# Ranking stage of a graph network kernel: two chains of running counts, transposed marks from compared rows, one product for both base parts

## The chip, the cores and the metric

The kernel runs on one core of one Trainium2 chip. The metric is the device time of one execution in microseconds (us). An edge list of 200,000 edges and 6,250 nodes comes in, and everything, the sorting of the edges too, is done in one launch.

## The reference

Four graph layers run one after another over the same edges `src`, `dst`. Cut to what the edges are used for:

```python
a = segment_sum(transformed[etypes, src], dst)              # layer 0, four steps, then a GRU cell
h_prime = segment_sum(attention[:, None] * h[src], dst)     # layer 1, softmax over each source node
dst_emb = segment_sum(h[src], dst)                          # layer 2
seg_sum, seg_max, cnt = ...(edge_attr, src)                 # layer 3, by source node, then two dense layers
```

The kernel turns these gathers and sums into dense products with a count matrix (which source meets which destination how often). To build it, each edge must first be put into its place. Node number n is written as a high part n >> 7 (49 values) and a low part n & 127 (128 values). Each edge gets two ranks: its place among the edges of its (high source, high destination) pair, and its place by source node. A rank is the start of the edge's group, plus the number of edges of the group in earlier units, plus the number of those ahead of it in its own unit. The order inside a group is that of the edges.

## The kernel before, in words

The edges lie as 128 partitions by EC = 1568 columns. A **unit** is BT = 8 columns, so there are NBT = 196 units.

- **Load stage** (lines 177 to 244): edge numbers are loaded and split; `sF` and `dF` hold the high parts, `lF` the low part of the source, all in f32.
- **Count stage** (lines 247 to 468): for each unit `marks` (lines 172 to 174) writes one-hot marks on DVE: `S` (49 wide, of `sF`) and `M` (49 + 128 = MW = 177 wide, of `dF` and `lF`). PE sums S^T M over the 8 columns (`counted`), ACT stores the sum as row u of `hist`. At its end `base` (49 x 177, int32) holds the starts of all groups.
- **Ranking stage** (lines 473 to 691): for each unit, the marks again, in a ring of four buffers, written two units ahead. PE transposes the eight columns of `S` (L519, `turned`), ACT copies them to SBUF twice, as `sT` and, times 1024, as `sK` (L582, L583). `equal` (L524) is sT^T sT, which tells which edges of a column share a high source part; DVE masks it with the triangle `tri` into `Gm` (L610, `earlier`): the earlier edges of the same column. A PSUM bank `psH` holds the running count: it starts from the low ten bits of `base` (L534), and column by column S^T M is added (L540); after each, ACT copies it out as `pre` (L590) and PE waits for that copy before it adds the next column. So the columns of a unit form one chain PE, ACT, PE, ACT. The look-up of column j sums three products into `psQ`: sT with `pre` (L542), sK with the high bits of `base` (L543) and Gm with M (L545). DVE reads two numbers an edge out of `psQ` (L625, L627, `read`), adds the unit's counts to `base` (L654), splits it anew (L614 to L617, `based`), and makes addresses of the numbers (L636 to L644, `placed`). GpSimd writes each column's 128 payloads to their addresses in DRAM by an indirect DMA (L685): eight a unit, waiting for two units at a time.
- Then the **count matrix stage** from line 694 on (from about 3003 us), which reads `rec_d`, and the layers.

The order of the work on each engine is written out by hand. DVE's order in one unit n (`batch`) is: read the first half, marks of unit n + 2, `base` and its split for n + 1, `Gm` for n + 1, read the second half, addresses of n. PE's is: transposes for n + 1, then (once `Gm` of n is there) columns 0 to 3, `equal` for n + 1, columns 4 to 7. DVE reuses an address buffer after four units, once the scatters from it have landed (`s_sc`). SP has no work in this stage but `keys_d` at its start and `pos_d` at its end.

The few lines that set the pace of the scatters:

```python
for c in range(2):
    pool.wait_ge(s_pos[2 * c], i + 1)
    pool.wait_ge(s_pos[2 * c + 1], i + 1)
    pool.sem_inc(s_tick, 1)
    for b in (2 * c, 2 * c + 1):
        for j in range(BT):
            pool.indirect_dma_start(rec_d, ...posS[b][:, j:j + 1]..., payS[b][:, j:j + 1], None).then_inc(s_sc[b], 16)
```

## Time and profile before

| | us |
|---|---|
| median of 3 runs (lowest, highest) | 12895.67 (12892.86, 12899.3) |
| the profiled execution, own time | 12896.18 |
| its span, first to last instruction | 12894.7 |
| first instruction of the count stage on DVE | 161.5 |
| first of the ranking stage on DVE | 724.1 |
| first scatter, start of the last scatter | 757.7, 2996.2 |
| first instruction of the next stage on DVE | 3003.2 |
| time of TensorE's clock, mean granted over the span | 0.839 |

The profile is of one execution. PE is TensorE's matmuls, PEld its weight loads, DVE VectorE, ACT ScalarE, POOL GpSimd, SP SyncE, and a name with q is the queue of that engine. Times in a row are us from the span's start, or ns where a group's mean is given. Duration and spacing of instructions differ: an instruction starts before the last one has fully drained, so costs of a sequence are taken from start to start.

### The profile page before, as it was taken

The page shows a single profiled execution, that of the slowest core. Times are in us where ns is not written, and L with a number is a line of the kernel's source. Part 1 is how long each engine was busy: PE and PEld are TensorE (multiplying, and loading weights), DVE is VectorE, ACT ScalarE, POOL GpSimd, SP SyncE. Part 2 cuts the span into 40 slices and gives each one's busy share as a digit, 9 for nine tenths or more (in the row PEclk, how much of TensorE's full clock was granted, in tenths as well). Part 3 has the DMA queues.
Part 4 walks back from the last instruction along what each step waited for, and adds up shares of the span by engine and source line. Part 5 has one row for each costly group of instructions (what it writes and reads, how often), then busy time and mean ns, then how long its engine had stood idle before and what let it go on. Part 6 is the DMA issues. An engine that isn't in the chain of part 4 may idle for free. (4 is left out here: it accounts for less than half of the span.)

```text
span 12894.7 us, 236425 instructions
## 1 busy us (share of the span) xinstructions
PE 10246.1 (79%) x63003; PEld 5092.4 (39%) x63003; DVE 7645.9 (59%) x21231; ACT 4719.9 (37%) x8572; POOL 6485.6 (50%) x8415
## 2 busy tenths in 40 slices
PE   3578888886777777777698988998899999956668
PEld 2333333332222222222364445665666665511113
DVE  5967777776777777777557775000110156589960
ACT  2323333335777777777520001000100100057740
POOL 0047777776666666666448885677467300000020
PEclk9965555557999889998899999999899999966679
DMA  2000000003444444444359997998599699833349
GB/s 59 0 3 0 0 0 0 0 0 112 160 159 160 159 159 159 158 160 158 134 204 389 387 388 263 353 369 313 217 375 370 229 414 405 361 130 150 150 189 385
DMA packets 933769, 2508.65 MB, mean 195 GB/s; under 512 B 251366, under 2 KB 748416, under 8 KB 824745
## 3 DMA queue, kind: packets, MB, share of 16 engines
q1 hardware_dynamic: 661034, 2096.56, 42.9%
q0 software_dynamic: 272192, 404.52, 9.4%
q8 instruction: 382, 6.26, 0.2%
q14 instruction: 161, 1.32, 0.0%
HBM read 1712.99 MB, written 794.56 MB: 194 GB/s over the span
## 5 line engine op out<-in xcount | busy, mean ns | idle before, releaser
L1341 PE MATMUL ps_all<-C,H 128*64 128x512 f16 x28812 | 3363.4, 383 | 96.8 <-issue 52.5
L800 POOL DMA_DIRECT2D cnt_d<-R x3984 | 2181.4, 548 | 1125.6 <-ACT R L759 609.5
L759 ACT ACTIVATE R<-ps_all 128x512 f16<-128x512 f32 x3984 | 2366.1, 597 | 971.9 <-DMA cnt_d<-R 693.0
L1341 PEld LDWEIGHTS ps_all<-C,H 128*64 128x64 bf16 x28812 | 1915.4, 110 | 1430.5 <-issue 225.7
L685 POOL DMA_INDIRECT rec_d<-payS,posS x1568 | 1607.7, 1025 | 1224.4 <-issue 622.3
L986 POOL DMA_INDIRECT srt_d<-row,plS x1568 | 1958.4, 1249 | 496.7 <-issue 464.6
L781 PE MATMUL ps_all<-R,Dw 128*128 128x512 f16 x3984 | 1481.4, 423 | 802.3 <-ACT R L759 784.5
L777 PE MATMUL ps_all<-Kw,Sw 128*128 128x512 f16 x3984 | 1179.0, 424 | 122.3 <-DVE Kw L743 59.4
L738 DVE TENSOR_TENSOR Sw<-ioH,slT 128x512 f16<-128x512 f16 x996 | 688.8, 692 | 938.0 <-PE ps_all L781 929.5
L781 PEld LDWEIGHTS ps_all<-R,Dw 128*128 128x128 f16 x3984 | 411.3, 103 | 1933.9 <-ACT R L759 1710.3
L743 DVE TENSOR_SCALAR Kw<-ioH,kkT 128x512 f16<-128x512 f16 x3984 | 1136.7, 348 | 0.0
L590 ACT ACTIVATE pre<-ps_all 49x177 f16<-49x177 f32 x1372 | 433.7, 316 | 1473.4 <-PE ps_all L540 1473.4
L1436 ACT ACTIVATE RT<-ps_all,gb 64x256 f32<-64x256 f32 (+1 forms) x100 | 46.4, 464 | 1861.3 <-PE ps_all L1371 1861.3
L740 DVE TENSOR_TENSOR Dw<-idH,smT 128x512 f16<-128x512 f16 x996 | 681.1, 684 | 0.0
L1982 POOL DMA_INDIRECT sg<-seg_d,endI x49 | 58.1, 1186 | 1208.3 <-POOLq L91 1193.6
L625 DVE SCALAR_TENSOR_TENSOR pq<-ps_all,M 128x49 f32<-128x49 f32 x1568 | 312.8, 199 | 566.7 <-PE ps_all L545 566.7
L777 PEld LDWEIGHTS ps_all<-Kw,Sw 128*128 128x128 f16 x3984 | 417.8, 105 | 581.2 <-issue 297.5
L540 PE MATMUL ps_all<-M,S 128*49 128x177 bf16 x1372 | 476.0, 347 | 158.4 <-ACT pre L590 158.4
L1925 PE MATMUL ps_all<-ad,ones 3*128 3x384 bf16 (+1 forms) x686 | 320.1, 467 | 341.2 <-ACT ps_all L1895 340.4
L543 PE MATMUL ps_all<-hi,sK 49*128 49x177 f16 x1568 | 551.2, 352 | 0.0
L545 PE MATMUL ps_all<-M,Gm 128*128 128x177 bf16 x1568 | 513.5, 328 | 0.0
L427 PE MATMUL ps_all<-M,S 128*49 128x177 bf16 x1568 | 271.4, 354 | 301.5 <-DVE M L174 301.5
(425 smaller groups left out, 14553.4 us busy)
## 6 DMA issues: line engine op xcount, KB each, us to landing
C<-cnt_d SPq DMA_DIRECT2D x1408, 896.0 KB, 12.1
C<-csum_d SPq DMA_DIRECT2D x98, 3136.0 KB, 15.4
cnt_d<-R SPq DMA_DIRECT2D x3984, 64.0 KB, 1.8
cnt_d<-R POOLq DMA_DIRECT2D x3984, 64.0 KB, 1.8
csum_d<-cs SPq DMA_DIRECT2D x168, 896.0 KB
seg_d<-res POOLq DMA_DIRECT2D x32, 1568.0 KB, 12.7
slab<-srt_d POOLq DMA_DIRECT2D x32, 808.5 KB, 18.1
rec_d<-payS,posS POOLq DMA_INDIRECT x1568, 2.1
```

Of the source, the lines that this page charges most:

```text
L543: pe.matmul(column(j), sK[h][:, j, :], hi16[h][:, :], start=False, stop=False, skip_group_check=True)
L545: mm = pe.matmul(column(j), Gm[h][:, j, :], M[b][:, j, :], start=False, stop=True, skip_group_check=True)
L685: pool.indirect_dma_start(rec_d, bass.IndirectOffsetOnAxis(posS[b][:, j:j + 1], 0), payS[b][:, j:j + 1], None).then_inc(s_sc[b], 16)
L738: dve.tensor_tensor(Sw[h][:, :, :], across(ioH[:, 0:P], STR), slV[:, :, bass.ds(w, 1)].broadcast_to((P, STR, P)), ALU.is_equal).then_inc(s ...
L740: dve.tensor_tensor(Dw[h][:, :, :], across(idH[:, :], STR), smV[:, :, bass.ds(w, 1)].broadcast_to((P, STR, P)), ALU.mult).then_inc(s_sd[h], 1)
L743: dve.tensor_scalar(Kw[q][h][:, :], ioH[:, :], kkT[:, bass.ds(i * 4 + (q * SW + u), 1)], None, ALU.is_equal).then_inc(s_mk[q], 1)
L759: act.activation(R[q][u][:, :], ps[q][u % 2], ACT.Copy).then_inc(s_ev[q], 1)
L777: pe.matmul(ps[q][h], Sw[h][:, q, :], Kw[q][h][:, :], start=True, stop=False)
L781: pe.matmul(ps[q][h], Dw[h][:, q, :], R[q][(u + 3) % 4][:, :], start=False, stop=True).then_inc(s_mm[q], 1)
L800: eng.dma_start(cnt_d[half][bass.ds(to[q][u], HP, step=QP), :], R[q][u][half:P:2, :]).then_inc(done[q * 4 + u], 16)
L986: pool.indirect_dma_start(srt_d, bass.IndirectOffsetOnAxis(self.plS[k][:, j:j + 1], 0), self.row[k][:, j, :], None).then_inc(self.s_pl[k], 16)
L1341: mm = pe.matmul(acc[u % 2][d * D:(d + 1) * D, :], Hc[:, s, m * D:(m + 1) * D], C[b][:, k, d, :], start=s == 0 and m == 0, stop=s == NB - ...
```

## The change

The ranking stage is written anew in four places, and a small part is added to the count stage.

1. `psH` becomes two banks. Both begin from `base` (`based`, L561). Bank 0 takes columns 0, 1, 2 one by one; bank 1 takes columns 0 to 3 at once, then 4, 5 and 6. ACT copies `pre` 1, 4, 2, 5, 3, 6, 7 in that order, each into a buffer of its own.
2. `turned`, `copied`, `sK` go. In the count stage PE transposes `sF` itself (13 products, L447), ACT copies the result as bf16 rows to `rowS` (4 copies, L484), SP stores it in `row_d` (DRAM). In the ranking stage SP reads a unit's row of 8 x 128 numbers back, to 113 partitions at once, into a ring `rk` of four (L533), and DVE compares it with the partition's number and multiplies (L650): partitions 0 to 48 of `sT` hold the transposed marks, partitions 64 to 112 the same times 2048.
3. `lohi` holds the low eleven bits of `base` on partitions 0 to 48 and the high bits on 64 to 112, so one product of 113 rows looks up both. `base` is kept 1024 too high, and `less` takes 1024 off the low bits.
4. PE's order in a unit changes, and it no longer waits for `Gm` before the first counts.

```diff
+                    sp.wait_ge(s_rc, 4)
+                    rows = row_d.rearrange("(b c p) -> c b p", c=P, p=P)
+                    sp.dma_start(rows[:, 0:RB - 1, :], rowS[:, 0:RB - 1, :]).then_inc(s_rd, 16)
+                    sp.dma_start(rows[0:EC - (RB - 1) * P, RB - 1, :], rowS[0:EC - (RB - 1) * P, RB - 1, :]).then_inc(s_rd, 16)
+                    sp.wait_ge(s_rd, 32)
...
-                    dve.tensor_scalar(base[:, 0:NB], G[:, 0:NB], float(P), None, ALU.mult)
-                    dve.tensor_copy(base[:, NB:MW], st2[:, :]).then_inc(s_G, 1)
+                    dve.tensor_scalar(base[:, 0:NB], G[:, 0:NB], float(P), 1024.0, ALU.mult, ALU.add)
+                    dve.tensor_scalar(base[:, NB:MW], st2[:, :], 1024.0, None, ALU.add).then_inc(s_G, 1)
+                    link(dve.tensor_scalar(isHi[:, :], six[0:KB, :], float(D), None, ALU.is_ge))
+                    dve.scalar_tensor_tensor(lane[:, :], isHi[:, :], -float(D), six[0:KB, :], ALU.mult, ALU.add)
+                    dve.tensor_scalar(times[:, :], isHi[:, :], 2047.0, 1.0, ALU.mult, ALU.add)
+                    dve.tensor_scalar(less[:, :], isHi[:, :], -1024.0, 1024.0, ALU.mult, ALU.add)
...
+                    for b in range(RB):
+                        n = min(P, EC - b * P)
+                        mm = pe.transpose(bank(3 + b // 4)[0:n, b % 4 * P:(b % 4 + 1) * P], sF[:, b * P:b * P + n], ident[:, :])
...
+                    def rows(u, b):
+                        sp.dma_start(rk[b][:, :].rearrange("p (a e) -> p a e", a=1),
+                                     row_d.rearrange("(a u e) -> a u e", a=1, e=BT * P)[:, bass.ds(u, 1), :].broadcast_to(
+                                         (KB, 1, BT * P))).then_inc(s_rk[b], 16)
+                    for b in range(4):
+                        rows(b, b)
+                    with sp.Fori(1, NBT // 4) as i:
+                        for b in range(4):
+                            sp.wait_ge(s_sT, i * 4 + (b - 3))
+                            sp.sem_inc(s_tick, 1)
+                            rows(i * 4 + b, b)
...
+                        pe.wait_ge(s_mk[b], i + 1)
+                        pe.wait_ge(s_b, n + 1)
+                        if later(i, 1) or b:
+                            pe.wait_ge(s_pa, n * 3)
+                            pe.wait_ge(s_pb, n * 4)
+                        pe.sem_inc(s_tick, 1)
+                        based(0, h)
+                        tallied(0, b, 0).then_inc(s_ha, 1)
+                        based(1, h)
+                        for j in range(4):
+                            mm = tallied(1, b, j)
+                        mm.then_inc(s_hb, 1)
                         pe.wait_ge(s_Gm, n + 1)
                         if later(i, 1) or b:
                             pe.wait_ge(s_prod, n * 2 - 1)
-                        looked(i, b, h, 0)
+                        looked(b, h, 0)
+                        pe.wait_ge(s_pa, n * 3 + 1)
+                        tallied(0, b, 1).then_inc(s_ha, 1)
+                        looked(b, h, 1)
+                        pe.wait_ge(s_pb, n * 4 + 1)
+                        tallied(1, b, 4).then_inc(s_hb, 1)
...
+                        for k, j in ((0, 1), (1, 4), (0, 2), (1, 5), (0, 3), (1, 6), (1, 7)):
...
+                            act.activation(pre[j][:, :], psH[k], ACT.Copy).then_inc((s_pa, s_pb)[k], 1)
...
+                    def marked(i, b):
+                        marks(dve, b, i * (4 * BT) + b * BT).then_inc(s_mk[b], 1)
+                        dve.wait_ge(s_rk[b], i * 16 + 16)
+                        dve.tensor_scalar(sT[b][:, :, :].rearrange("p k e -> p (k e)"), rk[b][:, :], lane[:, 0:1], times[:, 0:1],
+                                          ALU.is_equal, ALU.mult).then_inc(s_sT, 1)
...
-                        dve.tensor_scalar(part[0][:, :], base[:, :], 1023, None, ALU.bitwise_and)
-                        link(dve.tensor_scalar(part[1][:, :], base[:, :], 10, None, ALU.arith_shift_right))
-                        dve.tensor_copy(lo16[h][:, :], part[0][:, :])
-                        dve.tensor_copy(hi16[h][:, :], part[1][:, :]).then_inc(s_b, 1)
+                        dve.tensor_scalar(part[0:NB, :], base[:, :], 2047, None, ALU.bitwise_and)
+                        link(dve.tensor_scalar(part[D:KB, :], base[:, :], 11, None, ALU.arith_shift_right))
+                        dve.tensor_scalar(lohi[h][:, :], part[:, :], less[:, 0:1], None, ALU.subtract).then_inc(s_b, 1)
```

How this moves PE's instructions in the ranking stage. Before, the end of a unit and the begin of the next (`M_19`, `S_17` are the marks of unit 0, `M_20`, `S_18` those of unit 1):

```order
L545 MATMUL ps_all<-M_19,Gm_75 128x177
L542 MATMUL ps_all<-pre_84,sT_71 128x177
L543 MATMUL ps_all<-hi_81,sK_73 128x177
L545 MATMUL ps_all<-M_19,Gm_75 128x177
L519 MATMUL ps_all<-identb,S_93 49x128 x8
L534 MATMUL ps_all<-lo_80,identb 49x177
L540 MATMUL ps_all<-M_20,S_18 49x177
L542 MATMUL ps_all<-lo_80,sT_72 128x177
L543 MATMUL ps_all<-hi_82,sK_74 128x177
L545 MATMUL ps_all<-M_20,Gm_76 128x177
```

After, at the same place:

```order
L568 MATMUL ps_all<-pre_95,sT_80 128x177
L570 MATMUL ps_all<-M_19,Gm_84 128x177
L561 MATMUL ps_all<-lohi_88,identb 113x177
L564 MATMUL ps_all<-M_20,S_18 49x177
L561 MATMUL ps_all<-lohi_88,identb 113x177
L564 MATMUL ps_all<-M_20,S_18 49x177 x4
L568 MATMUL ps_all<-lohi_88,sT_81 128x177
L570 MATMUL ps_all<-M_20,Gm_85 128x177
L564 MATMUL ps_all<-M_20,S_18 49x177
L568 MATMUL ps_all<-pre_89,sT_81 128x177
L570 MATMUL ps_all<-M_20,Gm_85 128x177
```

A unit had 48 products (8 transposes, 8 for `equal`, 1 + 7 for the counts, 24 for the look-ups) and now has 36 (8 for `equal`, 2 + 10, 16). Seven of them stand ahead of the wait for `Gm` where one product and eight transposes of the next unit had stood around it.

DVE between the two readings of a unit, in the changed kernel (`rk` is the row read back, `part` and `lohi` the split base):

```order
L176 TENSOR_TENSOR S_104<-iota,sF 128x392
L177 TENSOR_TENSOR M_106<-iota,dF 128x8x49
L178 TENSOR_TENSOR M_106<-iota,lF 128x8x128
L650 TENSOR_SCALAR sT_82<-rk_78,lane,times 113x1024
L696 TENSOR_TENSOR base<-base,hist 49x177
L658 TENSOR_SCALAR part<-base 49x177
L659 TENSOR_SCALAR part<-base 49x177
L660 TENSOR_SCALAR lohi_88<-part,less 113x177
L654 TENSOR_TENSOR Gm_85<-ps_all,tri 128x1024
```

The compare L650 is new, and one conversion of the split is gone. GpSimd's rows are the same as before, eight indirect DMAs a unit.

## Rows read from the trace of the kernel before

**Rows 1.** Busy time by window: the count stage and the ranking stage.

```profile
core 0: us, PE busy (x) PEld busy (x) DVE busy (x) ACT busy (x) POOL busy (x), PEclk, DMA share, GB/s
500.00:600.00 100.00, 48.46 (x280) 36.80 (x280) 97.94 (x104) 34.27 (x54) 0.00 (x0) 1.00 0.00 0
1000.00:1500.00 500.00, 419.89 (x2099) 190.01 (x2097) 362.57 (x2105) 169.63 (x391) 356.44 (x349) 0.50 0.02 0
```

**Rows 2.** Groups by line and shape, 1000 to 2500 us, ranking stage.

```profile
line engine op names shapes xcount | busy us, mean ns | idle before us <-releasers
L685 POOL DMA_INDIRECT rec_d<-payS,posS x1047 | 1074.6, 1026 | 426.3 <-issue 419.9 <-DVE payS L644 6.4
...
L534 PE MATMUL ps_all<-lo,identb 49*49 49x177 f16 x131 | 41.3, 315 | 134.6 <-DVE Gm L610 134.6
```

**Rows 3.** Timeline of one unit, 999.9 to 1011.4 us, DVE's and PE's turning points.

```profile
999.91 0.21 DVE L625 SCALAR_TENSOR_TENSOR pq<-ps_all,M 128x49 f32<-128x49 f32 x1 [2.92 <-PE ps_all L545]
...
1001.28 0.56 DVE L172 TENSOR_TENSOR S<-iota,sF 128x392 bf16<-128x392 f32 x1
...
1002.24 1.22 DVE L174 TENSOR_TENSOR M<-iota,lF 128x1024 bf16<-128x1024 f32 x1
...
1003.37 0.33 DVE L654 TENSOR_TENSOR base<-base,hist 49x177 int32<-49x177 int32 x1
...
1003.61 0.32 PE L542 MATMUL ps_all<-pre,sT 49*128 49x177 f16 x1
...
1004.28 1.05 PE L519 MATMUL ps_all<-identb,S 128*49 128x128 bf16 x8
...
1004.67 1.21 DVE L610 TENSOR_TENSOR Gm<-ps_all,tri 128x1024 bf16<-128x1024 f32 x1
...
1005.81 0.19 DVE L625 SCALAR_TENSOR_TENSOR pq<-ps_all,M 128x49 f32<-128x49 f32 x1
...
1006.33 0.32 PE L534 MATMUL ps_all<-lo,identb 49*49 49x177 f16 x1 [1.00 <-DVE Gm L610]
...
1007.27 0.17 DVE L636 CAST rI<-rr 128x8 int32<-128x8 f32 x1
...
1008.26 0.17 DVE L644 COPY payS<-payI 128x8 int32 x1
...
1011.35 0.21 DVE L625 SCALAR_TENSOR_TENSOR pq<-ps_all,M 128x49 f32<-128x49 f32 x1 [2.92 <-PE ps_all L545]
```

**Rows 4.** Timeline of GpSimd's scatters: start, duration, idle time before.

```profile
1009.21 0.97 POOL L685 DMA_INDIRECT rec_d<-payS,posS  x1 [2.12 <-issue]
...
1014.42 1.30 POOL L685 DMA_INDIRECT rec_d<-payS,posS  x1 [0.30 <-issue]
...
1032.18 0.96 POOL L685 DMA_INDIRECT rec_d<-payS,posS  x1 [2.14 <-issue]
...
1057.86 0.97 POOL L685 DMA_INDIRECT rec_d<-payS,posS  x1 [1.83 <-issue]
...
1071.07 1.98 POOL L685 DMA_INDIRECT rec_d<-payS,posS  x1 [0.30 <-issue]
```

**Rows 5.** DVE's timeline beside the scatter that starts at 1014.42 us.

```profile
1013.67 1.22 DVE L174 TENSOR_TENSOR M<-iota,lF 128x1024 bf16<-128x1024 f32 x1
```

**Rows 6.** The scatter's line over the whole span.

```profile
L685 POOL DMA_INDIRECT rec_d<-payS,posS x1568: 962/967/2035, 757.7 to 2996.2; - x196
```

**Rows 7.** DVE's tensor-scalar instruction on f16, next stage.

```profile
L743 DVE TENSOR_SCALAR Kw<-ioH,kkT x3984: 332/346/420, 3028.4 to 6302.0; 128x512 f16<-128x512 f16 x200
```

**Rows 8.** Timeline of the start of the ranking stage.

```profile
724.10 0.34 SPq L504 DMA_DIRECT2D keys_d<-srcF  x1
...
731.27 1.22 DVE L610 TENSOR_TENSOR Gm<-ps_all,tri 128x1024 bf16<-128x1024 f32 x1 [2.10 <-PE ps_all L524]
```

**Rows 9.** Issue to landing of `keys_d`, from its line L504.

```profile
DMA to landing us min/median/max: 3.8/3.8/3.8
```

**Rows 10.** DMA issues of the page: a load of SP (KB, us to landing).

```profile
C<-cnt_d SPq DMA_DIRECT2D x56, 448.0 KB, 5.3
```

More of the change, by code:

```diff
@@ L167, in build @@
             hist = sb(rank, "hist", [NB, NBT, MW], F16)
+            lane, times, less = (sb(rank, n, [KB, 1]) for n in ("lane", "times", "less"))
             def marks(dve, h, at):
@@ L458, in _ @@
                 def _(act):
+                    for k in range(4):
+                        act.wait_ge(s_rt, k + 1)
+                        n = 4 if k < 3 else 1
+                        m = P if k < 3 else EC - 12 * P
+                        act.activation(rowS[0:m, k * 4:k * 4 + n, :],
+                                       bank(3 + k)[0:m, 0:n * P].rearrange("p (b e) -> p b e", e=P), ACT.Copy).then_inc(s_rc, 1)
                     with act.Fori(0, NBT // 2) as i:
@@ L476, in build @@
                 s_sc = dma_sems(*(f"c_scattered{k}" for k in range(4)))
[L477 to L481 removed]
+                s_rk = sems(ph, *(f"c_rows{k}" for k in range(4)))
+                (s_tick, s_v, s_b, s_sT, s_G, s_Gm, s_pa, s_pb, s_ha, s_hb, s_Q, s_prod) = sems(
+                    ph, *("c_" + n for n in ("tick", "dve", "base", "turned", "equal", "earlier", "counts0", "counts1",
+                                             "counted0", "counted1", "looked", "read")))
+                rk = [sb(ph, f"rk{k}", [KB, BT * P], BF16) for k in range(4)]
+                sT = [sb(ph, f"sT{k}", [KB, BT, P], BF16) for k in range(4)]
                 Gm = [sb(ph, f"Gm{h}", [P, BT, P], BF16) for h in range(2)]
[L483 to L486 removed]
+                part = sb(ph, "part", [KB, MW], I32)
+                lohi = [sb(ph, f"lohi{h}", [KB, MW], F16) for h in range(2)]
+                pre = [None] + [sb(ph, f"pre{j}", [KB, MW], F16) for j in range(1, BT)]
                 pq = [sb(ph, f"pq{h}", [P, 4, MW]) for h in range(2)]
@@ L516, in _, with equal @@
                 def _(pe):
-                    def turned(m):
+                    def equal(b):
                         for j in range(BT):
-                            mm = pe.transpose(psT[0:NB, j, :], S[m][:, j, :], identb[:, :])
-                        mm.then_inc(s_T, 1)
-                    def equal(h):
-                        for j in range(BT):
-                            mm = pe.matmul(psG[:, j, :], sT[h][:, j, :], sT[h][:, j, :], start=True, stop=True)
-                        mm.then_inc(s_G, 1)
@@ new lines, in equal, with based, tallied @@
+                            mm = pe.matmul(psG[:, j, :], sT[b][0:NB, j, :], sT[b][0:NB, j, :], start=True, stop=True)
+                        mm.then_inc(s_G, 1)
+                    def based(k, h):
+                        pe.matmul(psH[k], identb[0:KB, 0:KB], lohi[h][:, :], start=True, stop=True)
+                    def tallied(k, b, j):
+                        return pe.matmul(psH[k][0:NB, :], S[b][:, j, :], M[b][:, j, :], start=False, stop=True,
+                                         skip_group_check=True)
@@ L549, in batch, with looked @@
+                    def looked(b, h, j):
+                        pe.matmul(column(j), sT[b][:, j, :], (pre[j] if j else lohi[h])[:, :], start=True, stop=False,
+                                  skip_group_check=True)
+                        return pe.matmul(column(j), Gm[h][:, j, :], M[b][:, j, :], start=False, stop=True,
+                                         skip_group_check=True)
                     def batch(i, b, final):
@@ L660, in _ @@
                     based(0)
-                    for h in range(2):
-                        marks(dve, h, h * BT).then_inc(s_mk[h], 1)
+                    for b in range(2):
+                        marked(0, b)
                     dve.wait_ge(s_G, 1)
```

94 lines of the change are left out of this document (33 added, 61 removed).

## The prediction

> **What bounds the kernel now.** I read the busy time by window first, since the change touches one stage. In [rows 1] the count stage has DVE busy 98 us of 100: its two marks buffers set the pace, and PE's clock is granted in full (1.00). In the ranking stage no engine is full, and the clock is 0.50, so PE runs at 1.2 GHz. The stage's scatters run from 757.7 us to 2996.2 + 0.97 us [rows 6]: 2239.5 us for 196 units, 11.43 us a unit. This is 17% of the execution, and all that can be won lies in it.
>
> The timeline of one unit [rows 3] shows a loop of PE and DVE. The reader is to see two waits. PE's first product of a unit waits 1.00 us for `Gm` (L610); DVE's first reading (L625) waits 2.92 us for the look-ups of the first four columns. Between them: DVE works 6.4 us from the first reading to the end of `Gm` (999.91 to 1006.3), then PE and ACT need 5.0 us for the first half (1006.33 to 1011.35). 6.4 + 5.0 = 11.4, the period. The groups confirm it: 134.6 us of waiting for `Gm` over 131 units, 1.03 each [rows 2].
>
> Then GpSimd, which the page calls half busy. In [rows 4] almost every scatter starts 0.30 us after the last one has ended. Only after sixteen of them, a pair of units, comes a real wait (2.12, 2.14). So GpSimd is close behind: from [rows 2] a scatter takes 1.026 us busy and 426.3/1047 = 0.407 us idle. Of the idle time 0.304 is the constant gap (printed as 0.30 or 0.31), which leaves 0.103 x 8 = **0.82 us of true waiting a unit**. The bare need is 8 x (0.967 + 0.304) = 10.17 us a unit, with the duration most scatters have [rows 4, 6]; the mean of 1.026 adds 8 x 0.059 = 0.47. The row at 1057.86 (1.83) waits for no new unit: it is the second scatter of a pair. Sixteen such rows stand in the stage, one in 12 units, 1.53/12 = 0.13 us a unit, and I leave that stall in place. GpSimd's own period today is thus 10.17 + 0.47 + 0.13 = 10.77 us, against 11.43 now. Whatever PE, ACT and DVE gain, at most about 0.7 us a unit comes out unless scatters get cheaper, and nothing in the change touches them.
>
> **The change, part by part.**
>
> *PE and ACT.* 48 products a unit become 36, and ACT no longer copies the transposed marks. The old order spends 0.22 us a product in a look-up (three products from 1003.61 to 1004.28 [rows 3]). At 0.24 us, to allow for changes of weight shape, the new path from the split of `base` to the end of column 3 is 18 products: 7 counts, 8 look-ups, 3 more counts, 4.3 us, and 0.2 for signals. ACT's copies for one chain lie beside products of the other, so I add nothing for them. Seven of the 18 run while DVE makes `Gm`.
>
> *DVE.* Start to start, a unit takes it 8.5 us now (999.91 to 1008.4 [rows 3]). `base` and the four steps of its split take 1.3 (1003.37 to 1004.67), so the one conversion that goes is worth about 0.2; the compare of 1024 bf16 numbers comes. Its nearest row is the f16 tensor-scalar of 512 [rows 7]: 0.346 us in duration. Below: not under that. Above: L174, 1024 numbers of f32 in 1.13 us [rows 3]. I take 0.45, near the first, because type and form match it. DVE then needs 8.8 us a unit.
>
> *The loop of both.* First reading to the split of `base`: 1.4 + 2.1 + 0.45 + 1.15 = 5.1 us; then 4.5 us of PE: 9.6 us. In those 4.5 DVE has `Gm`, second reading and addresses to do, 3.8 us, so PE's path ends last. 9.6 is under 10.77: **GpSimd becomes the bound**, and DVE will stand waiting for scatters of four units back to land. Of the 1.8 us that the loop of PE and DVE saves, most goes into that wait.
>
> *Scatters next to DVE.* Here lies the uncertain term. A scatter that starts beside certain DVE work takes longer: the one at 1014.42 took 1.30 us [rows 4], and ended 0.9 us after L174, which ran from 1013.67 to about 1014.8 [rows 5]; that at 1071.07 took 1.98. It looks as if the scatter's start waits for the end of the running instruction. Today scatters start at fixed places of DVE's unit, and that costs 0.47 us. Once they run without pause these places move. Were the starts spread evenly, an instruction of length d would cost d²/2 over the 1.27 us between starts: marks 0.48, 0.48 and 1.13, `base` and its split 0.37 and four of about 0.2, compare 0.45 (0.10/1.27 = 0.08 us) give together about 0.87 us. The marks alone are 0.68 of it. Bounds: 0.4 (today's places stay) and 0.9. I take the middle, 0.65.
>
> The Trainium skill, SBUF — State Buffer, section "Who interferes with whom", says that a DVE instruction in a two-port mode, tensor-scalar among them, takes the port pair that it shares with GpSimd, and that the loser is fully blocked for the whole instruction. By that rule read at its worst, one scatter of each unit waits out the whole compare: 10.77 + 0.45 = 11.22 us a unit, an end at 12853 us. The trace agrees that scatters are held up beside DVE, by the rows just named.
>
> *Row loads on SP.* 231 KB a unit; a load of twice that landed after 5.3 us [rows 10]. They are asked for four units ahead, over 40 us. Cost between 0 and, if the wait shows at all, some tenths; I take 0. Cover: the ring of four.
>
> *Start of the stage.* The first row load stands behind `keys_d`, issued at 724.10 and landed 3.8 us later [rows 8, 9]. DVE has its first marks by 727.0 and will wait to about 729.5. `Gm` of unit 0, at 731.27 now, comes 1 us or so later, while two units at 9.6 instead of 11.4 give back 3.6. First scatter about 3 us earlier: -3.
>
> *Count stage.* Thirteen transposes of f32 run while DVE makes its first two marks (4.2 us). The nearest row is L519, eight in bf16 in 1.05 us at half clock [rows 3]: 0.13 each, four times that at most for f32, 1.7 to 6.8 us in all. In the middle, DVE's third marks come 1 us late. Four small DVE instructions near its end: 0.5. Together +1.5, between 0 and 5. The row store lies under 400 us of marks.
>
> **Sum.** GpSimd's unit becomes 10.17 + 0.65 + 0.13 = 10.95 us. 196 x (11.43 - 10.95) = 94. With -3 and +1.5: -95. The profiled execution took 12896.18 us, half a us over the median of the runs. **12801 us.** The stages behind are the same code, and I leave them alone.
>
> **Rivals.**
> 1. *PE, ACT and DVE still bound.* The loop of 9.6 us would have to be 11.0 or more, by a compare at full f32 cost (+0.7) and products that drain at each change of shape (18 at 0.3: +1.1). For: PE's clock stays low. Against: each is over its nearest row. At 11.2 us: 196 x 0.23 = 45 less, 12850. Chance 0.06.
> 2. *Nothing comes out.* Scatters are held up 1.15 us a unit, so GpSimd's unit is about 11.4 and the time within 0.2%, 12871 to 12921. The same holds if the port rule's worst case comes on top of evenly spread starts. Chance 0.05.
> 3. *Slower, by scatters locked onto the worst places.* DVE restarts when a scatter has landed, so its unit is tied to GpSimd's and the starts may lock where they hurt most: one in each unit at the begin of L174, costing 1.98 - 0.967 = 1.01 [rows 4], one beside the compare, 0.35. Then 10.17 + 0.13 + 1.36 = 11.66 us, 196 x 0.23 = +45, 12941. The point from which it decides is 11.43, i.e. 1.13 us of hold-up a unit against 0.47 now. Against it: today only a few rows reach 1.98. Chance 0.04.
>
> That the change does not do what it says would be a compare that takes its row late each time; four units of lead speak against it, and I count it in rival 3.
>
> **Numbers.** Forecast 0.85, rivals 0.06, 0.05, 0.04. Only differences over 0.2% (26 us) can be told from none here. Faster: 0.85 + 0.06 = 0.91; same 0.05; slower 0.04. The range: held up as little as today, 10.7 us, gives 12750; held up 0.9 us, 11.2, gives 12850, and 12860 takes in rival 1. The cases outside hold about 0.15 with the far ends.
>
> **What the next profile should show.** The scatter line with idle gaps of 0.30 throughout, and no 2.1 us wait after sixteen; its mean at 1.03 to 1.08 us; 8.8 us of DVE a unit with its wait now in front of L686, for a landing; PE busy far below 84%, clock still 0.50; L650 at 0.35 to 0.55 us; first scatter near 755. I am wrong if GpSimd still waits 2 us for each pair (then the loop of 9.6 was mis-sized), or if its mean duration passes 1.1 us.

## The result and the profile after

| | us |
|---|---|
| changed kernel, median (lowest, highest; runs) | 12672.43 (12657.24, 12683.11; 8) |
| kernel before, beside it | 12898.51 (12892.86, 12903.81; 8) |
| ratio, 95% interval | 0.9823 (0.9813 to 0.9834) |
| profiled execution, its own time and span | 12683.03, 12681.6 |

The change takes off 226 us (1.8%). The forecast was 95, with about 145 at the far end of its range, so the time lies below the range. The first look is at the scatters' line over the whole span:

```profile
L727 POOL DMA_INDIRECT rec_d<-payS,posS x1568: 963/969/2025, 773.1 to 2854.3; - x196
its engine sat idle before it (us, times) until:
  DVE payS L687: 614.1, 24
  issue: 470.4, 1544
who waited for it (us, times):
  DVE posS L686: 295.7, 176
...
DMA to landing us min/median/max: 2.1/3.3/6.1
```

Against [rows 6] the first scatter starts 15.4 us later, and all of them run for 2082.2 us instead of 2239.5: 10.62 us a unit instead of 11.43. That is 157 us won. DVE now waits for landings 176 times, in front of L686. Groups by line and shape, 1000 to 2500 us, columns as in [rows 2]:

```profile
L727 POOL DMA_INDIRECT rec_d<-payS,posS x1135 | 1155.1, 1018 | 345.8 <-issue 340.0 <-DVE payS L687 5.8
...
L668 DVE SCALAR_TENSOR_TENSOR pq<-ps_all,M 128x49 f32<-128x49 f32 x1135 | 231.4, 204 | 17.3 <-issue 10.5 <-PE ps_all L570 4.8
...
L561 PE MATMUL ps_all<-lohi,identb 113*113 113x177 f16 x284 | 109.5, 386 | 518.6 <-DVE lohi L660 518.6
```

345.8/1135 = 0.305 us a scatter is the constant gap alone; before it was 0.407. **GpSimd is the bound of the stage.** DVE hardly waits for PE any more (4.8 us in all), and PE waits 3.65 us a unit (518.6/142) for the split of `base`. The same in the timeline of one unit, DVE and PE, and the scatter that lies beside the compare:

```profile
998.95 1.22 DVE L178 TENSOR_TENSOR M<-iota,lF 128x1024 bf16<-128x1024 f32 x1
1000.08 0.56 DVE L650 TENSOR_SCALAR sT<-rk,lane,times 113x1024 bf16<-113x1024 bf16 x1
1000.56 0.33 DVE L696 TENSOR_TENSOR base<-base,hist 49x177 int32<-49x177 int32 x1
...
1006.43 0.17 DVE L686 TENSOR_TENSOR posS<-hi,ps 128x8 int32<-128x8 int32 x1 [1.20 <-DMA rec_d<-payS,posS]
```

```profile
1002.26 0.37 PE L561 MATMUL ps_all<-lohi,identb 113*113 113x177 f16 x1 [3.67 <-DVE lohi L660]
...
1008.83 0.35 PE L570 MATMUL ps_all<-M,Gm 128*128 128x177 bf16 x1
```

```profile
1000.18 0.97 POOL L727 DMA_INDIRECT rec_d<-payS,posS  x1 [0.30 <-issue]
```

The compare costs DVE 0.48 us start to start (1000.08 to 1000.56), and the scatter beside it takes its bare 0.97. PE needs 6.9 us for its unit (1002.26 to 1009.2, the end of the second row). Busy by window, columns as in [rows 1]:

```profile
500.00:600.00 100.00, 49.10 (x285) 37.10 (x283) 97.94 (x105) 11.29 (x36) 0.00 (x0) 0.50 0.00 0
1000.00:1500.00 500.00, 325.70 (x1692) 177.00 (x1692) 405.50 (x2263) 100.84 (x329) 384.98 (x378) 0.50 0.08 23
```

Then comes the surprise. The code of the next stage, the count matrix stage, is untouched, and its 3984 `Kw` instructions, which ran from 3028.4 to 6302.0 us [rows 7], 3273.6 us, now take 3188.4:

```profile
L785 DVE TENSOR_SCALAR Kw<-ioH,kkT x3984: 332/346/416, 2886.8 to 6075.2; 128x512 f16<-128x512 f16 x200
```

I cut both traces at the barriers between the stages:

```
stage            before    after    difference
load              160.6    161.5     +0.9
count             561.4    560.8     -0.6
ranking          2279.5   2137.4   -142.1
count matrix     3319.4   3233.7    -85.7
the rest         6572.1   6586.4    +14.3
```

The ranking stage's -142.1 is 15.4 lost at its start and 157.3 won behind it. So there are three things to explain: a late start, a unit of 10.62 instead of 10.95, and 86 us from a stage that was not touched.

### The profile page after: what moved, and what is told of

It reads as the page before. It is cut to its first block and busy times, and to the rows that moved or that the text cites. A ratio compares the mean times of both kernels' runs of the same rounds, so it can differ in the third digit from the quotient of the medians.

```text
span 12681.6 us, 232126 instructions
## 1 busy us (share of the span) xinstructions
PE 9658.2 (76%) x60664; PEld 4955.6 (39%) x60664; DVE 7709.1 (61%) x21236; ACT 4238.4 (33%) x8087; POOL 6494.0 (51%) x8415
## 5 line engine op out<-in xcount | busy, mean ns | idle before, releaser
L727 POOL DMA_INDIRECT rec_d<-payS,posS x1568 | 1604.7, 1023 | 1084.5 <-DVE payS L687 614.1
L823 PE MATMUL ps_all<-R,Dw 128*128 128x512 f16 x3984 | 1451.2, 413 | 782.7 <-ACT R L801 758.5
L819 PE MATMUL ps_all<-Kw,Sw 128*128 128x512 f16 x3984 | 1134.3, 411 | 149.7 <-DVE Kw L785 84.8
L634 ACT ACTIVATE pre<-ps_all 113x177 f16<-113x177 f32 x1372 | 420.5, 322 | 1705.2 <-PE ps_all L564 1705.2
L561 PE MATMUL ps_all<-lohi,identb 113*113 113x177 f16 x392 | 151.2, 386 | 698.6 <-DVE lohi L660 678.3
L564 PE MATMUL ps_all<-M,S 128*49 128x177 bf16 x1960 | 522.9, 350 | 0.1
L1548 DVE TENSOR_TENSOR cs<-C 128x1792 f32<-128x1792 f16 (+1 forms) x175 | 349.3, 1996 | 243.9 <-DMA csum_d<-cs 241.8
```

The costliest lines, as they stand in the source:

```text
L564: return pe.matmul(psH[k][0:NB, :], S[b][:, j, :], M[b][:, j, :], start=False, stop=True, skip_group_check=True)
L727: pool.indirect_dma_start(rec_d, bass.IndirectOffsetOnAxis(posS[b][:, j:j + 1], 0), payS[b][:, j:j + 1], None).then_inc(s_sc[b], 16)
L819: pe.matmul(ps[q][h], Sw[h][:, q, :], Kw[q][h][:, :], start=True, stop=False)
L823: pe.matmul(ps[q][h], Dw[h][:, q, :], R[q][(u + 3) % 4][:, :], start=False, stop=True).then_inc(s_mm[q], 1)
```

## The experiments

Each run is timed beside the kernel before, and its ratio is to that. "Unit" is (last minus first scatter)/195.9; the bare need is 10.17.

| run | median us | ratio (95%) | first, last scatter | mean of a scatter ns | unit us |
|---|---|---|---|---|---|
| changed kernel | 12672.4 | 0.9823 (0.9813 to 0.9834) | 773.1, 2854.3 | 1023 | 10.62 |
| a_again | 12644.3 | 0.9818 (0.9802 to 0.9834) | 773.3, 2839.1 | 1013 | 10.55 |
| b_pad26 | 12799.7 | 0.9933 (0.9917 to 0.9950) | | | |
| b_count | 12886.1 | 0.9998 (0.9989 to 1.0008) | | | |
| a_pad230 | 12757.4 | 0.9901 (0.9884 to 0.9917) | | | |
| a_rows128 | 12688.3 | 0.9846 (0.9829 to 0.9862) | 757.2, 2884.7 | 1053 | 10.86 |
| a_onechain | 12624.8 | 0.9800 (0.9784 to 0.9817) | 773.6, 2831.0 | 1008 | 10.50 |
| a_cmp2 | 12619.6 | 0.9798 (0.9778 to 0.9818) | 774.5, 2809.9 | 994 | 10.39 |
| a_mark2 | 12748.1 | 0.9898 (0.9878 to 0.9918) | 773.4, 2939.4 | 1077 | 11.06 |
| a_order | 12622.7 | 0.9805 (0.9789 to 0.9822) | 757.2, 2823.7 | 1014 | 10.55 |
| a_best | 12814.5 | 0.9949 (0.9933 to 0.9966) | 757.7, 3009.2 | 1132 | 11.49 |
| a_bestpad | 12800.9 | 0.9935 (0.9918 to 0.9951) | | | |
| a_cmpfirst | 12628.2 | 0.9803 (0.9775 to 0.9831) | 758.0, 2823.2 | 1013 | 10.54 |

**The stage that was not touched.** Its time is set by SP. SP's queue issues 16 of the 32 stores of an iteration (GpSimd's the others), one every 0.6 to 0.7 us, and begins the next iteration without waiting. I took all iterations of 62 SP instructions and compared, position by position, the time from one to the next:

```
SP in the loop of the count matrix stage, median us to the next instruction
position                        before   after
0   branch back                  0.251   0.164
2   register load                0.456   0.334
22  address                      0.086   0.063
25  store of 64 KB               0.611   0.531
whole iteration                  13.18   12.85
```

The 10th and 90th percentiles at positions 0 and 25 lie within 0.001 us of the median. So each iteration pays a fixed price at fixed places of SP's program, and 249 x 0.33 = 82 us is nearly all that the stage gained. The changed kernel's SP program has 26 more instructions ahead of this loop as it is written; the trace shows 29, one pass of the new row loop counted, since the address moves of its four loads come on top. Two runs move the loop and nothing else: 26 empty semaphore increments in the kernel before (b_pad26, the diff here) and 230 in the changed one (a_pad230; 229 more stand in its trace, as one is joined to the wait beside it).

```diff
+                    for _ in range(26):
+                        sp.sem_inc(s_tick, 1)
                     sp.wait_ge(s_tab, 1)
```

> The kernel before, with 26 semaphore increments more in SP's program of the count stage, as many instructions as the change put ahead of SP's loop of the count matrix stage (82 against 56). Nothing else differs. Theory 'place of the code': that stage, unchanged by the change and yet 86 us shorter after it (3234 against 3319 us), is paced by SP's own queue, and its instructions cost more or less by where the loop lies in SP's program. Then this kernel's stage takes 3234 us as after, SP's branch 0.164 us instead of 0.251, and the time falls by about 86 us to 12812, with the ranking stage as before. Rival 'memory' (the new DRAM tensor moves the others) or 'history' (the clock's phase, what the earlier stage left): the stage stays at 3319 us and the time within 10 us of before.

> The changed kernel with 230 semaphore increments more in SP's program of the count stage: 256 more than before in all with the change's 26. Theory 'place of the code', if the place counts modulo a block of 256 instructions or a divisor: the count matrix stage goes back to 3319 us and the time up by about 86 us to 12758. If the place counts in another way the stage takes another value between. Rival 'memory' or 'history': stage and time stay at 3234 and 12672 us.

The `Kw` rows of the stage, b_pad26 and then a_pad230:

```profile
L745 DVE TENSOR_SCALAR Kw<-ioH,kkT x3984: 332/348/419, 3026.7 to 6212.9; 128x512 f16<-128x512 f16 x200
```

```profile
L787 DVE TENSOR_SCALAR Kw<-ioH,kkT x3984: 332/349/417, 2877.8 to 6166.8; 128x512 f16<-128x512 f16 x200
```

With 26 instructions that do nothing, these rows of the kernel before take 3186.2 us, 87 less, and it is 89 us faster in all. With 230, those of the changed kernel take 3289.0, 101 more, and 15 more than in the kernel before: the slow form is back, but it is not the same. **The place of SP's loop in its program is the cause.** A DRAM tensor more (`row_d`), the other candidate, is in the next run.

**The count stage alone.** b_count is the kernel before with the transposes of `sF`, the copies and the store of the rows (the first hunk of the change's diff, its transposes and the copies of ACT), and nothing that reads them.

> The kernel before with the change's part in the count stage alone (13 transposes, 4 copies, 2 stores to a new DRAM tensor), the ranking stage as before. It prices that part: forecast +1.5 us in the count stage, 0.8 by the two traces. SP's program is some 7 instructions longer, so by 'place of the code' the count matrix stage may take a third value; by 'memory' it takes 3234 us, since the new tensor stands where it stands in the changed kernel; by 'history' 3319.

No difference in the time: the count matrix stage takes 3321.6 us (3319.4 before), and thirteen transposes are free. So the added tensor is not the cause.

b_count also tells more of the place. It has three SP instructions more ahead of the loop, not some seven; a_pad230 has 29 + 229 = 258 more, and the dearest place moves with them:

```
SP in the same loop, median us to the next instruction
position                  before  b_count  a_pad230   after  b_pad26
0   branch back            0.251    0.251     0.294   0.164    0.164
22  address                0.086    0.164     0.078   0.063    0.063
23  address                0.078    0.078     0.160   0.076    0.076
25  store of 64 KB         0.611    0.547     0.537   0.531    0.531
whole iteration            13.18    13.20     13.25   12.85    12.84
```

Three instructions more move it from 25 back to 22; 258 more move it to 23, as 2 more would. That is what places that repeat after 256 would give. By this count it lies ahead of the loop in b_pad26 and in the changed kernel, which both have the fast form. The smaller costs around it do not move so exactly, and these runs do not show what sits at that place.

The clock of PE needs a second look. The window of b_count reads:

```profile
500.00:600.00 100.00, 48.44 (x280) 36.80 (x280) 97.94 (x104) 11.19 (x36) 0.00 (x0) 0.50 0.00 0
```

PE's granted clock is printed as 0.50, where the kernel before has 1.00 [rows 1]. Yet PE is busy for the same 48.4 us with the same 280 products. The durations of the products settle it: the kernel before over the stage, then b_count from 160 to 167.5 us and from 168 to 170 us:

```profile
L427 PE MATMUL ps_all<-M,S x1568: 346/355/355, 164.0 to 572.5; 128*49 128x177 bf16 x196
```

```profile
L437 PE MATMUL ps_all<-M,S x16: 240/241/260, 164.3 to 166.6; 128*49 128x177 bf16 x16
```

```profile
L437 PE MATMUL ps_all<-M,S x8: 346/355/355, 168.2 to 169.2; 128*49 128x177 bf16 x8
```

At a granted 1.00 such a product takes 240 ns (b_count to 167 us), at 0.50 it takes 355. In the kernel before all of them take 346 to 355 ns, so PE ran them at the slow rate from the start, and the 1.00 of [rows 1] is not borne out. The transposes did not halve the clock of this stage. It would matter little, since DVE is full (97.94 us of 100).

**The late start.** In the changed kernel the first three compares wait for their rows:

```profile
738.51 0.55 DVE L650 TENSOR_SCALAR sT<-rk,lane,times 113x1024 bf16<-113x1024 bf16 x1 [10.54 <-DMA rk<-row_d]
...
747.96 0.55 DVE L650 TENSOR_SCALAR sT<-rk,lane,times 113x1024 bf16<-113x1024 bf16 x1 [6.82 <-DMA rk<-row_d]
...
757.39 0.55 DVE L650 TENSOR_SCALAR sT<-rk,lane,times 113x1024 bf16<-113x1024 bf16 x1 [1.43 <-DMA rk<-row_d]
```

They are 9.4 us apart: so long takes one load of 226 KB. The load goes to 113 partitions. The Trainium skill, DMA: Bandwidth & Descriptors, section "Why a DMA increments its semaphore by 16 and not by 1", says that the number of DMA engines of such a transfer is the largest up to 16 that divides the slowest dimension of both of its sides. By that rule it is one for a prime like 113. a_rows128 loads 128 partitions, of which 113 are read:

```diff
-                rk = [sb(ph, f"rk{k}", [KB, BT * P], BF16) for k in range(4)]
+                rk = [sb(ph, f"rk{k}", [P, BT * P], BF16) for k in range(4)]
...
-                                         (KB, 1, BT * P))).then_inc(s_rk[b], 16)
+                                         (P, 1, BT * P))).then_inc(s_rk[b], 16)
```

> The changed kernel with the row loads written to 128 partitions instead of 113, 15 of them unused. Theory 'one engine': a load to 113 partitions is served by one of the 16 DMA engines, 9.4 us each, so the first compare waits to 738.5 us and the first scatter comes at 773. With 128 partitions a load lands within 3 us: first compare before 732, first scatter near 757, time 14 to 18 us less (12656), the pace of a unit the same 10.62 us. Rival: all readers want the same 2 KB of DRAM and that is the limit: loads get 128/113 slower, first scatter at 775 or later, time the same or up to 3 us more.

Its lines of the row loads, and of the scatters:

```profile
  DVE sT L650: 2.5, 1
...
DMA to landing us min/median/max: 3.1/3.3/5.5
```

```profile
L727 POOL DMA_INDIRECT rec_d<-payS,posS x1568: 963/967/2018, 757.2 to 2884.7; - x196
...
DMA to landing us min/median/max: 2.1/2.1/3.9
```

A load with more bytes lands in 3.3 us, as that rule has it (the number of engines itself is in no row), and the first scatter comes 16 us earlier, as forecast. The scatters, too, land in 2.1 us again instead of 3.3. And yet the kernel is no faster (0.9846): the unit became 10.86, for a scatter now takes 1053 ns on the mean. The ratio cannot be told from that of the changed kernel. Where do scatters get held up?

**What holds a scatter up.** I sorted the changed kernel's scatters by their start relative to that of the low marks L178 of DVE (S marks and high marks start 0.95 and 0.48 us ahead of it, the compare 1.13 us behind it):

```
start, us            -1.9 to -1.0  -0.9  -0.8  -0.7  -0.6  -0.5  -0.4  -0.3  -0.2  -0.1
scatters                      154    12     8    13    12    14    13    16    15    28
mean duration, us            0.97  1.34  1.25  1.14  1.05  0.98  1.33  1.23  1.10  1.01

start, us            -0.05 to 0  0 to 0.05   0.1   0.2   0.3   0.8   1.2   2.3 on
scatters                     12          8    16    16     9    59    87     1076
mean duration, us          0.97       1.62  1.98  1.88  1.78  1.31  0.97     0.97
```

The reader is to see a saw. A scatter that starts inside a marks instruction ends about 0.93 us after the next instruction of DVE begins, or after its bare 0.97, whichever is later. One that starts beside `Gm` or the readings pays nothing, and neither do the 87 beside the compare; but those all start 0.09 to 0.10 us into it, so of a later start this trace says nothing. So the cost depends on where in DVE's unit the scatters start, and DVE, which waits for landings, follows the scatters. Two runs were to separate "more DVE work" from "scatters meet the marks": a second compare (a_cmp2, the first diff) and a second low marks (a_mark2), each into a buffer that nobody reads. They turn out to say something else too.

```diff
+                        dve.tensor_scalar(extra[0:KB, :, :].rearrange("p k e -> p (k e)"), rk[b][:, :], lane[:, 0:1],
+                                          times[:, 0:1], ALU.is_equal, ALU.mult).then_inc(s_x, 1)
```

```diff
+                        dve.tensor_tensor(extra[:, :, :], across(iota[:, :], BT),
+                                          along(lF[:, bass.ds(i * (4 * BT) + b * BT, BT)], P), ALU.is_equal).then_inc(s_x, 1)
```

> The changed kernel with the compare done twice a unit, the second time into a buffer that nobody reads: DVE has 0.48 us more a unit, in a tensor-scalar that runs in a fast mode. Theory A (a scatter that starts beside it is not held: those beside L650 took 0.969 us): no scatter beside either compare is longer, the mean moves only by the new phase, between 1.00 and 1.06. Theory B (it takes the shared port pair and blocks): scatters that start beside the compares take up to 0.45 us more, and the mean is over 1.06.

> The changed kernel with the low marks made twice a unit, the first time into a buffer that nobody reads: DVE has 1.14 us more a unit in an instruction with two inputs in SBUF. Theory: each scatter that starts beside either waits for its end; with 1.13 more of 1.27 us covered nearly one scatter more a unit is held, a mean of 1.06 to 1.13 us. DVE needs 10.1 us a unit then, still under GpSimd's 10.9 to 11.5. Rival: the hold-up has to do with DVE's split of the base and not with marks: mean as in the changed kernel, 1.02.

```profile
L733 POOL DMA_INDIRECT rec_d<-payS,posS x1568 | 1558.2, 994 | 1086.9 <-DVE payS L693 624.0
```

```profile
L733 POOL DMA_INDIRECT rec_d<-payS,posS x1568 | 1689.3, 1077 | 1085.3 <-DVE payS L693 607.7
```

The first row is a_cmp2's: 0.46 us more work a unit for DVE, and a stage that is *faster*. The expectation's 1.00 to 1.06 us of mean was missed on the good side. In a_mark2 192 scatters start 0.3 us into the low marks, all with 1.78 us, and the unit grows to 11.06 us. But the two runs do not compare like with like, for in both another chain sets the pace. DVE's first reading in the two, from the waits between 1000 and 2500 us:

```profile
DVE pq L674 <- PE ps_all L572: 137.4, 145, 1.1
```

```profile
DVE pq L674 <- PE ps_all L572: 144.9, 136, 1.1
```

DVE waits about 1 us for PE in every unit (0.95 and 1.07) and no longer for landings. So these units are the loop of PE and DVE seen bare, and GpSimd keeps in step with it. Without the extra instruction, 0.46 us start to start and 1.13 us, the loop is 10.39 - 0.46 = 9.93 us and 11.06 - 1.13 = 9.93: twice the same. The long scatters of a_mark2 fill time that the loop takes anyway, and its 11.06 us is no price of holding scatters. What a_cmp2 shows is that with other starts a scatter takes 0.994 us on the mean: one of 1568 takes over 1.8 us, against 37 in the changed kernel.

The Trainium skill, SBUF — State Buffer, section "Who interferes with whom", has both rules: that an instruction of DVE with two inputs in SBUF contends with a GpSimd instruction that reads SBUF, and that a tensor-scalar in a two-port mode blocks it wholly. The first agrees with the traces (low marks: 1.31 to 1.98 us against 0.97; `Gm`, with an input in PSUM: 0.97). For the second the changed kernel gives no sign (0.97 beside L650), but the next run does.

**Moving the starts.** a_order has a_rows128's loads and DVE's compare between the high and the low marks. a_onechain is the changed kernel with one chain of running counts. Their diffs, in this order:

```diff
-                        marks(dve, b, i * (4 * BT) + b * BT).then_inc(s_mk[b], 1)
...
+                        dve.tensor_tensor(M[b][:, :, 0:NB], across(iota[:, 0:NB], BT), along(dF[:, cols], NB), ALU.is_equal)
                         dve.wait_ge(s_rk[b], i * 16 + 16)
...
+                        dve.tensor_tensor(M[b][:, :, NB:MW], across(iota[:, :], BT), along(lF[:, cols], P),
+                                          ALU.is_equal).then_inc(s_mk[b], 1)
```

```diff
-                        based(1, h)
-                        for j in range(4):
-                            mm = tallied(1, b, j)
...
+                        for j in range(1, 8):
...
+                            pe.wait_ge(s_pa, n * 7 + j)
+                            if j < 7:
+                                tallied(0, b, j).then_inc(s_ha, 1)
+                            mm = looked(b, h, j)
```

> The kernel of run a_rows128 with one instruction moved: the compare stands between the marks of the high destination part and the marks of the low source part. DVE restarts when a scatter of four units back has landed, 2.1 us after its start, and scatters start every 1.27 us. In a_rows128 the low marks (1.13 us) then begin just before a scatter's start in nearly every unit (148 scatters of 1.8 us and more), a scatter takes 1.053 us in the mean and a unit 10.86 us. Theory 'locked phase': the move makes the low marks begin 0.48 us later, just after a scatter's start, and the next start falls behind them; hardly a scatter is held, mean at 0.975 to 1.01, a unit 10.25 to 10.5 us, time 70 to 115 us under a_rows128 (12575 to 12620). Rival 'average': holds depend on how many us of such instructions there are, not on when: mean stays at 1.05, time within 10 us of a_rows128.

> The changed kernel with the running counts in one chain again (bank 0 alone, columns 0 to 6 one by one, ACT copies 1 to 7 in order); transposed marks and the one look-up product as changed. Theory 'scatters bound': the loop of PE and DVE has 1 us a unit and more to spare, so the pace stays 10.6 us a unit as long as the scatters are held up as much, time within 30 us of 12672, either way by their phase. Rival 'chains were needed': the loop goes over 10.6 us, GpSimd waits again for each pair, and the time rises by 50 us or more.

```profile
L731 POOL DMA_INDIRECT rec_d<-payS,posS x1568: 963/967/1892, 757.2 to 2823.7; - x196
```

a_order is better than a_rows128 by 65 us in the medians, 53 by the ratios, less than hoped (10.55 for 10.25 to 10.5). One reason is in its trace: scatters now start later in the compare (L652), in front of the low marks (L654).

```profile
1728.82 0.54 DVE L652 TENSOR_SCALAR sT<-rk,lane,times 113x1024 bf16<-113x1024 bf16 x1
1728.99 1.21 POOL L731 DMA_INDIRECT rec_d<-payS,posS  x1 [0.30 <-issue]
1729.28 1.22 DVE L654 TENSOR_TENSOR M<-iota,lF 128x1024 bf16<-128x1024 f32 x1
```

133 scatters start 0.16 to 0.28 us into the compare, take 1.10 to 1.22 us and end 0.92 us after it, as beside the marks. That is 24 us, 0.12 a unit. So **a compare holds a scatter too**, as the second rule says, if the scatter starts late enough in it; why it does not for one that starts at 0.09 to 0.10 us (0.97 in the changed kernel, 1.03 beside the first compare of a_cmp2) stays open. Another 134 start beside `base` (L700) and take 1.08 us. The theory behind this run, that only the marks hold, was too simple.

a_onechain loses nothing against the changed kernel: the second chain gives nothing here, since PE waits for DVE and DVE for landings in every unit.

By the saw, an order `base` and split, compare, marks should be best: a_best, and a_bestpad with 16 SP instructions more. In the diff `marked` moves behind the split; inside it the marks now follow the compare.

```diff
-                        marks(dve, b, i * (4 * BT) + b * BT).then_inc(s_mk[b], 1)
                         dve.wait_ge(s_rk[b], i * 16 + 16)
...
                                           ALU.is_equal, ALU.mult).then_inc(s_sT, 1)
+                        marks(dve, b, i * (4 * BT) + b * BT).then_inc(s_mk[b], 1)
...
-                        if ahead:
-                            marked(i + (b + 2) // 4, (b + 2) % 4)
...
+                        if ahead:
+                            marked(i + (b + 2) // 4, (b + 2) % 4)
```

> The kernel of a_rows128 with DVE's order changed: base and its split right after the first reading, then the compare, then the marks. By the locked phase the restart comes 2.1 us after the start of a scatter, the low marks then begin some 4.2 us later, at 6.4, just after the fifth start that follows (5 x 1.27 = 6.36), and the next start falls behind them. Forecast: a scatter mean of 0.97 to 1.00, a unit 10.2 to 10.45 us, ranking stage 2030 to 2075 us instead of 2107 in a_order, time 30 to 75 us under a_order (12545 to 12590). Rival 'average': mean 1.02 to 1.05 as in the others, time 12620 to 12690. Rival 'loop': the order delays PE, GpSimd waits for pairs.

> a_best with 16 semaphore increments more in SP's program of the count stage. Place of the code: the count matrix stage takes 3232 us, 3320 to 3335, or a value of its own, while the ranking stage is that of a_best within 5 us. If the count matrix stage stays at 3232, the place does not matter at each step of a few instructions.

It is the worst of all, 170 us above the changed kernel in the same session (a_again), and the theory of the saw failed here by more than 200 us. Its timeline:

```profile
1007.50 0.56 DVE L176 TENSOR_TENSOR S<-iota,sF 128x392 bf16<-128x392 f32 x1
...
1007.97 0.56 DVE L177 TENSOR_TENSOR M<-iota,dF 128x392 bf16<-128x392 f32 x1
...
1008.31 2.21 POOL L728 DMA_INDIRECT rec_d<-payS,posS  x1 [0.30 <-issue]
...
1008.45 1.22 DVE L178 TENSOR_TENSOR M<-iota,lF 128x1024 bf16<-128x1024 f32 x1
...
1009.59 1.22 DVE L654 TENSOR_TENSOR Gm<-ps_all,tri 128x1024 bf16<-128x1024 f32 x1
```

A scatter that starts 0.14 us ahead of L178, inside the high marks, was let go at their end in the changed kernel (1.04 to 1.09 us). Here it waits through L178 too, and ends 0.93 us behind it. 88 scatters took 2.47 us and 101 took 2.21, one in nearly each unit: locked onto the worst place. Two things had changed: the compare stands ahead of the marks, and `Gm` directly behind them. a_cmpfirst takes the first alone (the first half of that diff); a_again is the changed kernel once more.

> a_rows128 with the compare ahead of all marks, base and its split behind them as in the changed kernel. It asks why a_best failed: there scatters that started 0.1 to 0.4 us ahead of the low marks took 2.2 to 2.5 us, where in all other runs (compare behind or between the marks) such scatters took 1.0 to 1.35, being let through at the low marks' begin. By 'locked phase' a scatter starts here some 0.15 us ahead of the low marks, and the next one 1.1 us after their begin. Theory 'compare right ahead of the marks': the scatter is not let through, takes 2.2 us in nearly all units, mean 1.10 to 1.14, a unit 11.2 to 11.5. Rival 'base far from the marks' or another cause that lies in the order of the base: scatters take 1.0 to 1.35, mean 0.98 to 1.02, a unit 10.3 to 10.6.

> The changed kernel itself, on the chip and in the hour of a_best, to compare with. 12672 us, 0.982 of before; ranking stage 2137 us within 10.

In a_cmpfirst 176 scatters that start 0.1 to 0.4 us ahead of L178 took 0.99 to 1.37 us: the saw as before. So the compare ahead of the marks is not enough, and what is left is the moved `base` and split, by which `Gm` follows the marks, alone or together with the compare. Why that should keep a scatter from being let go one instruction earlier was not tried and stays open. a_bestpad also shows that 16 instructions more do not matter to the count matrix stage (3230.9 us): by the count above they push the dear place further ahead of the loop.

a_again says how well a time repeats: the same kernel had 10.55 instead of 10.62 us a unit in another execution, 15 us, and its median is 28 us lower in another session where the kernel before was 16 us lower. Differences under some 15 us a stage between these variants say nothing. a_order, a_onechain, a_cmp2 and a_cmpfirst lie together at 0.980 to 0.981, each with an interval that reaches the changed kernel's.

## Why the prediction was wrong

- **Right: what bounds.** GpSimd took over, its pair waits are gone, DVE waits in front of L686, PE fell from 84% to 65% busy in the window at the same clock of 0.50. Most of what PE, ACT and DVE gained was not realised. PE's path from the split to the end of column 3 took 4.3 us (1002.26 to 1006.57 in the unit shown), forecast 4.5.
- **Wrong: "The stages behind are the same code, and I leave them alone."** This is the largest miss: -86 us, shown in both directions by b_pad26 and a_pad230. The rows could have told that SP's issue sets that stage's pace, not how its price changes with place. Without it the median would be 12758 us, just inside the range, with the unit and the start still off, by -63 and +18 us.
- **Wrong in size: the unit of scatters.** Forecast 10.17 + 0.65 + 0.13 = 10.95; measured 10.17 + 0.45 + 0 = 10.62. The hold-up term is 8 x 0.056 = 0.45 by the mean of 1023 ns, close to the 0.47 of before: 39 us. The stall "I leave in place" (1.83 rows, 0.13 us a unit) is gone, no gap of the stage is above 0.5 us: 25 us. There were fifteen such rows, not sixteen, each behind the first scatter after a wait for a pair; why they went with those waits is not shown. Taking the middle of 0.4 and 0.9 stood on starts being spread evenly, and they are not: none falls between 0.35 and 0.70 us into the low marks. It also priced the compare at 0.08 us a unit, which cost nothing here (0.12 in a_order).
- **Wrong: row loads at 0, first scatter at -3 us.** It came 15.4 us later. The nearest row was a load of 128 partitions [rows 10]; 113 took 9.4 us a load, through one DMA engine by the rule cited above. The ring of four hid it afterwards, with little room: 9.4 of 10.62 us a unit.
- **Nearly right: compare 0.45 (0.48), count stage +1.5 (-0.6).** The loop of PE and DVE, forecast at 9.6 us, is 9.93 by a_cmp2 and a_mark2: too low by 0.3, and still under the scatters' 10.62.
- **Misread: PE's clock in the count stage, "granted in full (1.00)".** The products there take 346 to 355 ns, as at 0.50. No term hung on it.
- **Rival 3's mechanism is real.** Scatters locked onto bad places gave 10.86 and 11.49 us in a_rows128 and a_best. The last is above the 11.43 at which the stage would have lost. That the changed kernel did not fall there was in part luck, for nothing in the prediction says where its starts would lie. The port rule, too, did not act beside its compare since no scatter started late enough in it; in a_order it did.

The sum: of the 118 us between the forecast of -95 and the profile's -213, -86 are the count matrix stage, -63 the unit, +18 the start, -1 the count and load stages, and +14 lie in the stages behind. Those differ by as much between two profiles of one kernel: in a_again they take 25 us less than in the changed kernel's first.

## What to carry to other kernels

Before a stage is called untouched, ask which queue paces it; where it is a sequencer that issues without pause, a few instructions more or less ahead of its loop can be worth a good part of the edit (here 2.6% of the stage, 86 of 213 us), and empty instructions test that in one run. Where one engine's instructions hold another's, and the first then waits for the second, don't average over places: the starts gather, and moving a few instructions shifts the total (here by 1.4% between a_order and a_best). When a run adds work to test such a theory, look first whether the same engine still sets the pace. And look at the partition count of each new transfer before costing it by the bytes.

## What was not expected of the hardware

- SP's cost of issue depends on where the instruction stands in its program: the same store 0.611 or 0.531 us, the branch back 0.251 or 0.164. 26 instructions ahead changed it and 16 more did not; with three or 258 more than before the loop is slow, with its dearest place moved by three and by two. The Trainium skill, Runtime: NRT & Kernel Launch, section "Instruction fetch mechanics", says that instructions are fetched in blocks of 256. The repeat after 256 agrees; that fetching is the cause, no run here shows.
- A load of 226 KB to 113 partitions takes 9.4 us; one to 128 partitions lands after 3.3 us.
- A scatter that starts inside a marks instruction ends 0.93 us after it, and so does one that starts 0.16 to 0.28 us into the compare, but not at 0.09 to 0.10 us; in a_best some waited through two instructions.
- A printed clock is to be held against the products: the kernel before shows 1.00 in the count stage, with products of 355 ns, while b_count's take 240 at 1.00 and 355 at 0.50. The mean over its span, 0.839, is too high by about 0.02: b_count has 0.817.
